# Decoder layer with routed experts: the expert adds go into the output tensor instead of a scratch that is copied to it

## The edit

The scratch tensor `acc_scratch` goes. The output tensor has 3328 rows of 256 instead of 32 x 100 rows of 256, and takes the place of the scratch: the residual rows are stored to it and the experts add into it, pads into its last 128 rows. The copy at the end and the wait for it go. The host returns the first 3200 rows.

```diff
@@ def expert_block, @block.sync
             for b in (BLOCKS - 2, BLOCKS - 1):
                 sp.wait_ge(added[b % 2], landed(b))
-            sp.dma_start(out, acc[0:TOKENS, :]).then_inc(stored, 16)
-            sp.wait_ge(stored, 16)
@@
-def build_decoder(nc, t, out):
-    acc = nc.dram_tensor("acc_scratch", (TOKENS + P, D), F32).ap()
+def build_decoder(nc, t, acc):
@@
-        expert_block(nc, routing, slots, acc, out.rearrange("s l d -> (s l) d"), split)
+        expert_block(nc, routing, slots, acc, split)
@@
-    out = nc.dram_tensor("out", (SEQS, L, D), F32, kind="ExternalOutput").ap()
+    out = nc.dram_tensor("out", (TOKENS + P, D), F32, kind="ExternalOutput").ap()
     build_decoder(nc, t, out)
     r = run_bass_kernel_spmd(nc, [arrays], core_ids=[0])
-    return r.results[0]["out"]
+    return r.results[0]["out"][0:TOKENS].reshape(SEQS, L, D)
```

More of the change, by code:

```diff
@@ L1815, in low, with expert_block @@
         pool.tensor_tensor(self.lo[:], self.raw[:], self.hi[:].bitcast(F32), ALU.subtract).then_inc(self.p_lo, 1)
-def expert_block(nc, routing, slots, acc, out, split):
+def expert_block(nc, routing, slots, acc, split):
     with ExitStack() as ctx:
@@ L1878, in expert_block @@
         ordered = sem("ordered")
-        stored = sem("stored")
         TABLE, ORDER = 12, 3
```

## What the kernel has to compute

```python
def _L0_ffn_ref(x, Wg, W1, W2):
    xf = x.reshape(-1, c)                                  # 3200 rows of 256
    scores = xf @ Wg
    topk_scores, topk_idx = jax.lax.top_k(scores, TOPK)    # 2 of 8 experts
    topk_probs = jax.nn.softmax(topk_scores, axis=-1)
    combine = combine.at[jnp.arange(n)[:, None], topk_idx].set(topk_probs)
    h = jax.nn.silu(jnp.einsum('nc,ech->enh', xf, W1))
    eo = jnp.einsum('enh,ehc->enc', h, W2)
    return jnp.einsum('ne,enc->nc', combine, eo).reshape(b, t, c)
...
x = x + _L0_attn_ref(_layernorm(x, axis=-1), ...)
x = x + _L0_xattn_ref(_layernorm(x, axis=-1), ctx_1024, ctx_1024, mask_SxS2_ik0, ...)
x = x + _L0_ffn_ref(_layernorm(x, axis=-1), ...)
```

## Where the time went without the edit

| | |
|---|---|
| time, median of 3 runs | 1275.15 us (1273.15 to 1276.16) |
| profiled execution: its time, its span | 1276.97 us, 1275.2 us |
| mean granted TensorE clock | 0.955 of full speed |
| busy PE, DVE, ACT, POOL | 91%, 65%, 47%, 32% of the span |
| expert stage: first add issued, last add issued | 1049.8 us, 1258.7 us |
| 57 adds: GpSimd busy with issuing them | 88.2 us, 1547 ns each |
| 57 adds: from issue to landing, min/median/max | 3.6/3.8/8.6 us |
| GpSimd idle before adds, until an earlier add landed | 112.2 us, 46 times |
| GpSimd idle before adds, until VectorE had weighed `y` | 31.5 us, 10 times |

### Its profile

How to read it: one execution, slowest core, us unless ns; L and a number is a source line. 1 busy time by engine, 2 the same in 40 slices (tenths; PEclk the granted TensorE clock), 3 DMA queues, 4 the chain that set the end, 5 groups by cost and what they waited for, 6 DMA issues and landing times. The chain is left out here.

```text
span 1275.2 us, 28066 instructions
## 1 busy us (share of the span) xinstructions
PE 1158.0 (91%) x9931; PEld 944.1 (74%) x9931; DVE 831.7 (65%) x2718; ACT 598.6 (47%) x1234; POOL 407.6 (32%) x352
## 2 busy tenths in 40 slices
PE   4899999999958999999999999999999547999992
PEld 2566667766646888888888888888887436999992
DVE  5788888888636667768677777767767322444441
ACT  2666666666422545545545544544544212444440
POOL 1134444343441112213313323222322422444441
PEclk9899999999977999999999999999999768999996
DMA  4899980000037887787777797786784379444444
GB/s 136 184 198 199 195 175 1 1 1 1 1 89 169 199 190 173 190 225 185 204 196 186 201 238 186 200 210 168 207 214 126 129 282 307 76 77 80 79 60 124
DMA packets 171533, 193.20 MB, mean 152 GB/s; under 512 B 56569, under 2 KB 158918, under 8 KB 171334
## 3 DMA queue, kind: packets, MB, share of 16 engines
q1 hardware_dynamic: 150886, 169.78, 53.3%
q0 software_dynamic: 12304, 14.10, 6.8%
q10 hardware_dynamic: 8208, 7.53, 2.2%
HBM read 126.94 MB, written 94.37 MB: 174 GB/s over the span
## 5 line engine op out<-in xcount | busy, mean ns | idle before, releaser
L1374 DVE CUSTOM_DVE_ANT_0 scored<-psum_c,bias_row 100x362 f32<-100x362 f32 x512 | 263.2, 533 | 89.4 <-PE psum_c L1031 79.6
L1220 ACT ACTIVATE probs<-psum_c 121x800 f32<-121x800 f32 (+1 forms) x192 | 160.9, 838 | 75.0 <-PE psum_c L1056 74.9
L1031 PE MATMUL psum_c<-keys,queries 96*100 96x362 f32 x512 | 177.0, 375 | 8.2 <-DMA queries<-query_turn 6.8
L1052 PE MATMUL psum_c<-queries,keys 96*121 96x256 f32 (+1 forms) x768 | 160.8, 291 | 0.0
L296 PE MATMUL psum_m<-u_t,w_in 128*128 128x400 f32 x320 | 128.9, 537 | 8.7 <-DVE acc L543 8.6
L2043 POOL DMA_INDIRECT acc_scratch<-y,x x57 | 88.2, 1547 | 144.0 <-DMA acc_scratch<-y,x 112.2
L1056 PE MATMUL psum_c<-shift,shift_w 116*121 116x400 f32 (+1 forms) x384 | 133.4, 347 | 0.8 <-DVE shift L1383 0.8
L1052 PEld LDWEIGHTS psum_c<-queries,keys 96*121 96x121 f32 (+1 forms) x768 | 130.0, 184 | 1.7
L1031 PEld LDWEIGHTS psum_c<-keys,queries 96*100 96x100 f32 x512 | 82.9, 167 | 46.7 <-DVE row_max L1374 28.1
L1293 POOL TENSOR_TENSOR ctx_lo<-ctx_raw,ctx_hi 128x724 fp32r<-128x724 f32 x32 | 55.9, 1746 | 171.0 <-ACT ctx_hi L1184 171.0
L543 DVE SCALAR_TENSOR_TENSOR acc<-psum_m,conv_w,acc 128x396 f32<-128x396 f32 x144 | 88.6, 624 | 25.9 <-ACT acc L408 22.2
(11 more groups left out here) (222 smaller groups left out, 2634.5 us busy)
## 6 DMA issues: line engine op xcount, KB each, us to landing
keys<-key_turn SPq DMA_DIRECT2D x96, 362.0 KB, 5.7
slot_scratch<-in_empty SPq DMA_DIRECT2D x3, 8643.0 KB, 96.2
w_f<-split_scratch SPq DMA_DIRECT2D x8, 2048.0 KB, 17.5
key_turn<-k_hi SPq DMA_DIRECT2D x32, 362.0 KB, 5.1
key_turn<-k_lo SPq DMA_DIRECT2D x32, 362.0 KB, 6.3
ctx_raw<-in_ctx_t SPq DMA_DIRECT2D x32, 361.0 KB, 6.5
queries<-query_turn SPq DMA_DIRECT2D x192, 50.0 KB, 6.0
ws_raw<-in_w SPq DMA_DIRECT2D x16, 512.0 KB, 7.0
```

Of the source, the lines that this page charges most:

```text
L1031: pe.matmul(psum[0:L, KV + (h + 1) % 2, 0:CP], queries[p][:, r, j * L:(j + 1) * L], keys[p][:, r, :], start=True, stop=True).then_inc(pe_m ...
L1052: pe.matmul(out[:, QW * j:QW * (j + 1)], keys[p][:, 2 * g + j, cols], queries[p][:, 2 * g + j, :], start=j == 0, stop=False)
L1220: act.activation(probs[pr][0:rows, c, :].rearrange("p (a b) -> p a b", b=2 * L), score_pairs(psum[0:rows, first:first + 2, :].rearrange("p ...
L1374: dve.tensor_tensor_reduce(out=scored[h % 2][:], in0=psum[0:L, KV + (h + 1) % 2, 0:CP], in1=bias_row[:], scale=1.0, scalar=-3e38, op0=ALU. ...
```

## Timing with the edit

Run time went down by 0.82%.

The changed kernel took 1265.57 us, the median of 4 runs (1264.81 to 1267.57), against 1275.02 us of the kernel before in the same runs: ratio 0.9918, 95% interval 0.9899 to 0.9937. It is 9.45 us faster, not 12.2 us.

A forecast was written before the change was run, and what follows sets the result against it. TensorE and VectorE were taken to pace the expert stage almost to its end, then waiting adds and the lone copy. 1275.15 minus the copy's 12.2 us gave 1262.95, forecast as 1263.0 us, range 1260.0 to 1265.5.

The forecast's parts named there:

- the copy from the scratch to the output at the end: After the last add lands at 1262.53 us, SyncE copies 3200 KB; removing it was to win 12.2 us from issue to landing.
- nothing runs beside the copy: At the kernel's end, the copy was taken to run alone, so all its 12.2 us lie on the path setting the end.
- the half microsecond between the last landing and the end: At the end of the span, the 0.5 us after the last landing was expected to stay once the copy goes.
- adds into the output last as long as into the scratch: Expert stage: the 57 adds keep sizes, queues and order; another DRAM tensor with 1 KB rows gives no reason for another duration.
- The case that the prediction named against itself: Last four adds 3.2 us longer each into the output: 12.8 us come back, 1275.8 us; chance of slower 0.03.
- TensorE and VectorE set the pace of the adds almost to the end: Expert stage: adds are issued as each block is weighed, the last at 1250.88 us.
- only the last ones waiting for one another: End of expert stage: adds issued at 1249.39, 1254.04 and 1258.68 us, 4.6 us apart, 3.87 us of it issue to landing.

## Afterwards

### Why the prediction had the direction right and the size too large

- **What goes.** The prediction named the copy from the scratch to the output at the end, 3200 KB and 12.2 us from issue to landing, as all that leaves the path that sets the end. That is the main cause of the measured outcome, and it is shown both ways: with the copy back alone, behind adds into the output, the kernel took 1276.26 us against 1275.97 us of the kernel before (ratio 0.9999, interval 0.9982 to 1.0015), and with the adds left in the scratch and the copy alone gone it took 1266.05 us (ratio 0.9931, interval 0.9907 to 0.9955), which agrees with the change itself (0.9918).
- **Where it failed.** The prediction took it that nothing runs beside the copy, so that all 12.2 us are won, and that the half microsecond between the last landing and the end stays. Both were wrong, for one reason: they followed SyncE alone. At the end of a block every engine drains before all meet, and GpSimd's drain, 6.81 us from 1258.5 us on, ended at 1265.3 us. Under a copy that landed at 1274.7 us it cost nothing; with the copy gone it ends 2.8 us behind the last landing, and those 2.8 us, less the 0.2 us that SyncE waited before, are the missing 2.6. The gap from the last landing to the end is 3.1 us now (1262.7 to 1265.8 us), where the prediction had 0.5. That GpSimd's drain sets the end is shown by moving it: when GpSimd waited for its last add to land before draining, the end moved from 6.85 to 9.3 us behind the issue of that add, and the median to 1268.3 us. And with a copy of 128 rows put behind the last landing, which took 2.4 us, the end stayed 6.8 us behind the issue of the last add.
- **The sum.** From the kernel before to the changed one, 12.2 us minus 2.6 of drain and 0.27 by which the last add came later make 9.3 us; the spans differ by 9.4 and the medians by 9.45. The forecast was 1263.0 us, and 1265.57 us lies 0.07 us above its range to 1265.5.
- **The adds.** That adds into the output last as long as into the scratch, as predicted, was right: 3.8 us from issue to landing in both, 1547 ns of GpSimd each. The case that the prediction named against itself, adds much dearer because the output lies elsewhere in memory, didn't come: with the adds in the scratch and no copy it is 6.8 us from the last add to the end, against 6.85.
- **The pace ahead of the tail.** The prediction had TensorE and VectorE set the pace of the adds almost to the end, with only the last ones waiting for one another. That holds in both kernels, and the last add was issued at 1258.68 us before and 1258.95 us after. The profile puts GpSimd's idle time before 46 of the 57 adds down to the landing of an earlier one, but this can't be so for the add issued at 1244.80 us: the one before it, issued at 1241.38 us, landed 3.8 us later, at 1245.2 us, and the one before that, issued at 1237.94 us, had landed at 1241.7 us. VectorE had weighed its block 0.28 us ahead (1244.04 + 0.48 = 1244.52 us), in the changed kernel 0.28 us ahead of the add at 1245.14 us. Only the three adds behind it wait for one another, 4.6 us apart, in both kernels.

```profile
1244.04 0.48 DVE L2111 TENSOR_SCALAR y<-psum_f,x 128x256 f32<-128x256 f32 x1
```

- **How it could have been read.** The kernel before had GpSimd's drain of 6.81 us among the last instructions of the block, and it showed what such a drain does when nothing covers it, at the end of its attention stage. There the last scatter was issued at 1008.34 us and had landed by 1011.1 us, all other engines had drained by 1005.4 us, and the stage ended at 1014.0 us, when GpSimd's drain was over (lines of the kernel before):

```profile
L775 POOLq EVENT_SEMAPHORE  x2: 17/17/17, 1014.0 to 1014.1; - x2
...
L775 POOLq DRAIN  x1: 10638/10638/10638, 1003.3 to 1003.3; - x1
...
L775 SPq COMPARE_BRANCH  x1: 38/38/38, 1005.1 to 1005.1; - x1
```

- **What an add's bar leaves out.** An add's bar on GpSimd is 1.55 us long, its data lands 3.8 us after the issue, and the drain goes on for 5.05 us behind the last bar; neither shows among the busy times. The Trainium skill, "Perfetto Trace Analysis", section "DMA Instruction — SWDGE (GPSIMD)", says that the profiler ends such an instruction when its last descriptor is generated, not when the data has moved; the 1.55 us against 3.8 us agree with it.

### What to carry to other kernels

When a transfer at the end of a kernel goes, take for the new end not the next event in the same queue but the latest of all engines' last instructions, their drains included, and subtract only down to that. Here a copy of 12.2 us was worth 9.45, as its first 2.6 us behind the last landing had been hidden by GpSimd's drain. The indirect adds could go straight into the output tensor, with rows behind it for the pads: they cost what they cost in the scratch.

### What the runs showed of the hardware

- GpSimd's drain at the end of a block is not a constant. It took 0.18 us in a block with a memset alone. In the expert stage, with 57 adds and 8 scatters, it took 5.05 us behind the end of the last add's issue; counted from its start, 0.2 us ahead of that issue, it took 6.81 us, the same within 5 ns in seven kernels. In the attention stage, with 56 scatters, it lasted 4.6 us behind the last issue.
- In short blocks put behind the changed kernel, each with all its adds landed, it took 0.13, 0.70, 2.00 and 2.90 us behind 1, 8, 24 and 65 adds. It grows with the number of indirect DMAs, by 0.08 us each up to 24; why 65 adds to pad rows cost 2.90 us and the expert stage's 65 indirect DMAs 5.05 us isn't known.
- Waiting for the landing on GpSimd doesn't shorten the drain's own part in the expert stage: 5.05 us with the wait, and the end 2.5 us later against the last add.
- An indirect add of 128 rows of 1 KB into the output tensor landed as fast as one into the DRAM scratch, 3.8 us after its issue.
